# A 32-byte tile that moves the weights, the FFN activations and the incoming buffers in SBUF

## The chip, the cores and the metric
The kernel runs on all eight cores of one Trainium2 chip. The metric is the device time of one execution in microseconds, that of the slowest core. The 2048 rows of the input are divided, 256 to a core, and every core reads all weights; the cores exchange nothing.

## The reference
For every row of `x` (2 x 1024 rows of 512) the reference computes a layer norm and then two branches, and multiplies them:

```python
xn = _layernorm(x, axis=-1)
# branch s (the "B" weights, F = 1248): local Taylor terms plus a gated FFN
approx_up = xn @ up_w.T
delta = xn @ gate_w.T - local_point
approx_out = approx_up @ local_approx_output.T
for idx in range(6):
    m = idx + 1
    dterm = exp(log(abs(delta)) * m - discount_factor[idx])   # signed for odd m
    approx_out += (dterm * approx_up [* keep if m > 4]) @ fuse_weight[:, :, idx].T
s = approx_out + (silu(xn @ ffn_gate_w.T) * (xn @ ffn_up_w.T)) @ ffn_down_w.T
# branch g (the "A" weights, FF = 1792): integers in -1..1 with float scales
g = silu((silu(xn @ gate_w.T) * (xn @ up_w.T)) @ down_w.T)
out = x + s * g
```

## The kernel before
Everything is laid out by hand, one instruction stream per engine and a semaphore for every hand-over; the order is written out. Each of the 24 "units" is one slice of 128 hidden columns of an FFN: 14 units of A and 10 of B, in the order of the string `ORDER` (line 32).

**Number formats.** The kernel keeps float32 accuracy by splitting each float32 into a high part in fp32r and a low part that holds the rest (`xhi`/`xlo`, `whi`/`wlo`, `hhi`/`hlo`, `thi`/`tlo`, `fhi`/`flo`, `lhi`/`llo`). A product is three passes: high by high, high by low, low by high. The A weights are small integers: their gate and up parts are held in fp16 (`wint`) and are multiplied by `xhi16` and `xlo16`, two passes; their down part (`wdown`) is in fp32r and takes two passes.

**What TensorE reads.** A matmul has a stationary operand of 128x128, loaded by LDWEIGHTS (PEld in the profile), and a moving operand of up to 512 columns. There are two kinds here:
- The first layers (`times`, line 518, and `some`, line 523): the weights are stationary, and the moving operand is x, 256 columns of `xhi`, `xlo`, `xhi16` or `xlo16`. An A unit has 16 of them, all fp16, a B unit 24, all fp32r.
- The second layers (`down`, line 608; `taylor`, line 616; `last_down`, line 624): `hhi`, `hlo`, `thi` or `tlo` are stationary, and the moving operand is a row of weights (`wdown`, `whi`, `wlo`, `fhi`, `flo`), 512 columns for most, and 256 columns for the 24 at the very end, which divide the last result into halves.

**Order on TensorE.** 23 matmuls on a zeroed fp16 tile (`idle`) run first while the inputs arrive. Then come eight transposes of xn, the local products and unit 0, and then for each unit u `gate_up(u)` and `down(u - 2)`; at the end the Taylor products, the last `down` and the 24 short ones. `gate_up(u)` waits for `s_free` to reach u, which is h of unit u - 2, and for its weights; `down(u - 2)` waits for `hlo` of unit u - 2.

**The other engines.** SyncE issues all DMAs. ScalarE makes the high parts, SiLU and `wdown`; VectorE makes the low parts, `wint`, h and the Taylor terms. The 22 MB of weights come through `raw`, six slots of 6,144 bytes in each partition.

**Where tiles lie.** `sb(...)` takes the tiles one after the other from the bottom of SBUF, each rounded up to 32 bytes. In the built program `xrow` begins at byte 16,512 of each partition, and `xn`, `xhi`, `xlo`, `xhi16`, `xlo16` follow it; each begins at a remainder of 0 by 128. Behind them stand six small tiles of 224 bytes in all (`bn` to `unused`), and everything behind these begins at a remainder of 96:

| tile | start before | by 128 | start after | by 128 |
|---|---|---|---|---|
| xn | 20,608 | 0 | 20,608 | 0 |
| xhi, xlo | 24,704, 28,800 | 0 | 24,704, 28,800 | 0 |
| xhi16, xlo16 | 32,896, 34,944 | 0 | 32,896, 34,944 | 0 |
| ident, idle | 37,216, 37,728 | 96 | 37,248, 37,760 | 0 |
| raw | 38,240 | 96 | 38,272 | 0 |
| wint, wdown | 75,104, 83,296 | 96 | 75,136, 83,328 | 0 |
| whi, wlo | 91,488, 116,064 | 96 | 91,520, 116,096 | 0 |
| lhi, llo | 144,736, 148,832 | 96 | 144,768, 148,864 | 0 |
| fhi, flo | 167,264, 181,600 | 96 | 167,296, 181,632 | 0 |
| h32, hhi, hlo | 200,288, 202,336, 205,408 | 96 | 200,320, 202,368, 205,440 | 0 |
| thi, tlo | 212,576, 219,744 | 96 | 212,608, 219,776 | 0 |

All steps inside these tiles (128, 256 or 512 elements) are multiples of 128 bytes, so each operand that TensorE reads has its tile's remainder.

Of the kernel before, what the change touches and what calls it, by code (L numbers as in the profile page):

```python
# [6 lines left out]
P = 128  # L7
F32 = mybir.dt.float32
# [56 lines left out]
def build(nc, x, wA, wB, wlocal, wfuse, vec, dscale, out):  # L65
    with ExitStack() as ctx:
        def sb(name, shape, dt):
            return ctx.enter_context(nc.sbuf_tensor(name, shape, dt))
# [11 lines left out]
        xlo = sb("xlo", [P, KT, ROWS], F32R)  # L80
        xhi16 = sb("xhi16", [P, KT, ROWS], F16)
        xlo16 = sb("xlo16", [P, KT, ROWS], F16)
        bn = sb("bn", [P, RT, 6], F32)
        mv = sb("mv", [P, RT, 2], F32)
        negm = sb("negm", [P, 1], F32)
# [615 lines left out]
```

## Time and profile before

| | |
|---|---|
| median of 3 runs | 106.52 us (106.27 to 108.0) |
| the profiled execution | 106.08 us |
| its span on the slowest core (0) | 104.3 us |
| spans of the eight cores | 103.5 to 104.3 us |
| granted TensorE clock | 0.995 to 1.000 |
| TensorE matmul busy | 99.2 us, 95% |
| TensorE weight load busy | 85.4 us, 82% |
| VectorE busy | 72.3 us, 69% |
| ScalarE busy | 52.9 us, 51% |
| DMA | 22.67 MB, mean 217 GB/s |

The span is the time from the first to the last instruction on a core; the remaining 1.8 us of the profiled execution lie around it. Matmuls are pipelined, so the duration of one (273 ns for 256 columns) is longer than the distance from one to the next. What a matmul costs in a full stream is that distance: the difference between the starts of two rows divided by the matmuls between them.

### The profile page before, as it was taken

The numbers are of one execution on the slowest core, as the hardware profiler recorded it, in microseconds if no ns is written. First come the engines' busy times: TensorE is split into PE (matmuls) and PEld (weight loads), VectorE is DVE, ScalarE is ACT, GpSimd is POOL, SyncE is SP. The second block draws the span as 40 slices with busy tenths as digits, with TensorE's granted clock in tenths as the row PEclk, the third lists the DMA queues.
The fourth block names the chain that finished last, engine by engine and source line by source line (L and its number), as shares of the span: only waits on it lengthen the run. The fifth ranks groups of instructions, "written<-read, shape, count | busy, mean of one in ns | idle before, by whom it ended". The sixth has DMA issues, their size and how long they took to land.

```text
span 104.3 us, 1888 instructions; the slowest of 8 cores (103.5 to 104.3 us)
## 1 busy us (share of the span) xinstructions
PE 99.2 (95%) x689; PEld 85.4 (82%) x689; DVE 72.3 (69%) x153; ACT 52.9 (51%) x114; POOL 5.9 (6%) x15
## 2 busy tenths in 40 slices
PE   5999969999999999999999999999999999999980
PEld 4759969978978988898789898889887889888870
DVE  0596789729983997985795965497577796512571
ACT  5185775619444649654863773646556734230000
POOL 2092700000000000000000000000000000000000
PEclk9999999999999999999999999999999999999999
DMA  2978999999999999999999999996000000000202
GB/s 37 288 155 231 284 348 306 324 324 347 338 313 325 295 324 331 343 310 349 336 329 349 321 333 335 338 310 224 39 0 0 6 0 0 3 0 0 101 7 94
DMA packets 6344, 22.67 MB, mean 217 GB/s; under 512 B 832, under 2 KB 1344, under 8 KB 6336
## 3 DMA queue, kind: packets, MB, share of 16 engines
q1 hardware_dynamic: 6336, 22.57, 67.4%
q8 instruction: 5, 0.08, 0.3%
q14 instruction: 3, 0.02, 0.1%
HBM read 22.04 MB, written 0.52 MB: 216 GB/s over the span
## 4 chain that ended last, share of the span: by engine, by line
PE 83%; DMA 10%; DVE 1%; SPq 1%; ACT 1%; issue 0%; DVEq 0%
PE gate L518 24%; PE turned L608 24%; PE up L518 24%; DMA raw<-in_wB 7%; PE turned L616 7%; DMA xrow<-in_x 3%; PE up L616 1%; PE gate L616 1%; SPq L214 1%; DVE wlo L381 1%; PE turned L624 1%; ACT whi L292 1%; DVE late L493 0%; SPq L220 0%; DVE xn L508 0%
## 5 line engine op out<-in xcount | busy, mean ns | idle before, releaser
L381 DVE TENSOR_TENSOR wlo<-raw,whi 128x512 fp32r<-128x512 f32 x30 | 19.8, 686 | 6.6 <-ACT whi L292 6.3
L331 ACT ACTIVATE hhi<-h 128x256 fp32r<-128x256 f32 x24 | 10.0, 417 | 24.3 <-DVE h L459 24.2
L292 ACT ACTIVATE whi<-raw 128x512 fp32r<-128x512 f32 x30 | 17.7, 620 | 5.5 <-DMA raw<-in_wB 5.4
L608 PE MATMUL turned<-wdown,hhi 128*128 128x512 f32 x28 | 11.7, 417 | 0.0
L608 PE MATMUL turned<-wdown,hlo 128*128 128x512 f32 x28 | 11.0, 393 | 0.0
L459 DVE SCALAR_TENSOR_TENSOR h<-up,vecs,sg 128x256 f32<-128x256 f32 x14 | 6.7, 481 | 6.0 <-PE up L518 4.9
L472 DVE TENSOR_TENSOR hlo<-h,hhi 128x256 fp32r<-128x256 f32 x24 | 10.0, 418 | 1.0 <-ACT hhi L331 1.0
L389 DVE TENSOR_SCALAR wint<-raw 128x1024 f16<-128x1024 int32 x14 | 9.6, 683 | 0.0
L285 ACT ACTIVATE wdown<-raw 128x512 fp32r<-128x512 int32 x14 | 8.6, 617 | 0.0
L518 PE MATMUL gate<-xhi,wint 128*128 128x256 f16 x56 | 8.5, 275 | 0.0
L518 PE MATMUL up<-xlo,wint 128*128 128x256 f16 x56 | 8.4, 273 | 0.0
L518 PE MATMUL gate<-xlo,wint 128*128 128x256 f16 x56 | 8.4, 273 | 0.0
L518 PE MATMUL up<-xhi,wint 128*128 128x256 f16 x56 | 8.4, 273 | 0.0
L518 PEld LDWEIGHTS gate<-xhi,wint 128*128 128x128 f16 x56 | 4.4, 98 | 4.1 <-DVE h L459 2.5
L324 ACT ACTIVATE sg<-gate,vecs 128x256 f32<-128x256 f32 x14 | 6.5, 462 | 2.4 <-PE gate L518 2.4
L608 PE MATMUL turned<-whi,hhi 128*128 128x512 f32 x18 | 7.6, 421 | 0.0
L518 PEld LDWEIGHTS gate<-xhi,whi 128*128 128x128 f32 x40 | 5.9, 188 | 1.7 <-issue 1.0
L518 PE MATMUL gate<-xhi,whi 128*128 128x256 f32 x40 | 6.5, 284 | 0.8 <-DVE wlo L381 0.8
L608 PE MATMUL turned<-wlo,hhi 128*128 128x512 f32 x18 | 7.1, 394 | 0.0
L608 PE MATMUL turned<-whi,hlo 128*128 128x512 f32 x18 | 7.1, 392 | 0.0
L459 DVE SCALAR_TENSOR_TENSOR h<-up,sg 128x256 f32<-128x256 f32 x10 | 4.2, 422 | 3.6 <-PE up L518 3.5
L518 PE MATMUL gate<-xlo,whi 128*128 128x256 f32 x40 | 6.3, 280 | 0.0
(122 smaller groups left out, 189.5 us busy)
## 6 DMA issues: line engine op xcount, KB each, us to landing
raw<-in_wA SPq DMA_DIRECT2D x14, 768.0 KB, 13.1
raw<-in_wB SPq DMA_DIRECT2D x7, 768.0 KB, 12.8
raw<-in_wB SPq DMA_DIRECT2D x9, 256.0 KB, 8.1
fraw<-in_wfuse SPq DMA_DIRECT2D x3, 512.0 KB, 16.3
xrow<-in_x SPq DMA_DIRECT2D x2, 256.0 KB, 3.1
lraw<-in_wlocal SPq DMA_DIRECT2D x2, 128.0 KB, 3.3
lraw<-in_wlocal SPq DMA_DIRECT2D x1, 256.0 KB, 5.4
fraw<-in_wfuse SPq DMA_DIRECT2D x1, 256.0 KB, 11.7
```

The costliest lines, as they stand in the source:

```text
L214: sp.dma_start(target(u)[:, PARTS[p]], source(u)[:, PARTS[p]]).then_inc(s_part[u][p], 16)
L285: act.activation(wdown[:, a % WD, :], raw[:, u % RAW, DOWN].bitcast(I32), ACT.Copy).then_inc(s_wdown, 1)
L292: act.activation(whi[:, b % WB, PARTS[p]], raw[:, u % RAW, PARTS[p]], ACT.Copy).then_inc(s_whi[p], 1)
L324: act.activation(sg[:, u % 2, :], banks(u)[0][:, 0:ROWS], ACT.Silu, scale=vecs[:, GSC + NTH[u]:GSC + NTH[u] + 1] if ORDER[u] == "A" else 1 ...
L331: act.activation(hhi[:, u % HB, :], h32[:, u % 2, :], ACT.Copy).then_inc(s_hhi, 1)
L381: dve.tensor_tensor(wlo[:, b % WB, part], raw[:, u % RAW, part], whi[:, b % WB, part].bitcast(F32), ALU.subtract).then_inc(s_wlo[p], 1)
L389: dve.tensor_scalar(wint[:, a % INTS, :], raw[:, u % RAW, 0:2 * CW].bitcast(I32), 1.0, None, ALU.mult)\
L459: dve.scalar_tensor_tensor(out=h32[:, u % 2, :], in0=banks(u)[1][:, 0:ROWS], scalar=vecs[:, USC + NTH[u]:USC + NTH[u] + 1] if ORDER[u] == ...
L472: dve.tensor_tensor(hlo[:, u % HB, :], h32[:, u % 2, :], hhi[:, u % HB, :].bitcast(F32), ALU.subtract)\
L518: ins = pe.matmul(bank[:, 0:ROWS], w[:, k * P:(k + 1) * P], rows[:, k, :], start=(first and k == 0), stop=(final and k == KT - 1))
L608: ins = pe.matmul(acc[i][:, :], h[:, u % HB, i * P:(i + 1) * P], w, start=(n == 0 and p == 0), stop=(last and p == len(passes) - 1))
L616: ins = pe.matmul(bank, a[:, m, rows], w[:, m, cols], start=(start and m == terms[0] and p == 0), stop=(final and m == terms[-1] and p == 2))
```

## The change
One tile of 32 bytes per partition that nothing reads or writes is taken behind `xlo16`. All tiles that are taken later begin 32 bytes further on. No instruction is added, removed or moved: the five engines have the same instructions, in the same order, with the same waits.

```diff
         xhi16 = sb("xhi16", [P, KT, ROWS], F16)
         xlo16 = sb("xlo16", [P, KT, ROWS], F16)
+        trail = sb("trail", [P, 8], F32)
         bn = sb("bn", [P, RT, 6], F32)
         mv = sb("mv", [P, RT, 2], F32)
```

## Rows read from the trace of the kernel before

**Rows 1.** The page's head, its busy times, and clock and DMA in 40 slices.

```profile
span 104.3 us, 1888 instructions; the slowest of 8 cores (103.5 to 104.3 us)
PE 99.2 (95%) x689; PEld 85.4 (82%) x689; DVE 72.3 (69%) x153; ACT 52.9 (51%) x114; POOL 5.9 (6%) x15
...
PEclk9999999999999999999999999999999999999999
DMA  2978999999999999999999999996000000000202
```

**Rows 2.** The page's chain that ended last: shares of the span by line.

```profile
PE gate L518 24%; PE turned L608 24%; PE up L518 24%; DMA raw<-in_wB 7%; PE turned L616 7%; DMA xrow<-in_x 3%; PE up L616 1%; PE gate L616 1%; SPq L214 1%; DVE wlo L381 1%; PE turned L624 1%; ACT whi L292 1%; DVE late L493 0%; SPq L220 0%; DVE xn L508 0%
```

**Rows 3.** The same chain in order of time: start us, us, what.

```profile
4.96 7.73 DMA raw<-in_wB
...
12.71 0.64 ACT whi L292
...
14.31 1.64 PE gate L518 x12
...
26.33 1.40 PE up L518 x12
27.73 1.39 PE turned L608 x6
29.12 0.89 PE gate L518 x8
...
88.30 1.83 PE turned L608 x8
90.13 4.76 PE turned L616 x21
...
100.81 0.37 PE up L624 x3
```

**Rows 4.** Waits of engines: who waited for whom, us, times, longest.

```profile
PE gate L518 <- DVE wlo L381: 0.8, 1, 0.8
```

**Rows 5.** Timeline of all engines around the start of a unit.

```profile
66.51 0.48 DVE L459 SCALAR_TENSOR_TENSOR h<-up,vecs,sg 128x256 f32<-128x256 f32 x1 [1.78 <-PE up L518]
...
67.24 0.61 PE L518 MATMUL gate<-xhi,wint 128*128 128x256 f16 x4
```

**Rows 6.** Timeline of PE: fp16 matmuls of an A unit.

```profile
67.69 0.60 PE L518 MATMUL gate<-xlo,wint 128*128 128x256 f16 x4
68.12 0.60 PE L518 MATMUL up<-xhi,wint 128*128 128x256 f16 x4
```

**Rows 7.** Core 7: timeline of the last idle matmuls, then a window's busy times and clock.

```profile
4.22 1.05 PE L514 MATMUL gate<-idle 128*128 128x256 f16 x8
```

```profile
4.30:5.20 0.90, 0.90 (x9) 0.62 (x7) 0.87 (x4) 0.39 (x2) 0.00 (x0) 1.00 0.82 151
```

**Rows 8.** Timeline of PE near the end: fp32r matmuls, 256 columns of weights moving.

```profile
99.20 0.28 PE L624 MATMUL gate<-whi,hhi 128*128 128x256 f32 x1
99.32 0.28 PE L624 MATMUL gate<-whi,hlo 128*128 128x256 f32 x1
```

**Rows 9.** Timeline of PEld: two loads at the start of down, then four of a first layer.

```profile
68.89 0.19 PEld L608 LDWEIGHTS turned<-whi,hhi 128*128 128x128 f32 x1
69.00 0.19 PEld L608 LDWEIGHTS turned<-whi,hlo 128*128 128x128 f32 x1
...
71.21 0.54 PEld L518 LDWEIGHTS gate<-xhi,wlo 128*128 128x128 f32 x4
```

**Rows 10.** Groups by line: VectorE on tiles at 96, and at 0.

```profile
L381 DVE TENSOR_TENSOR wlo<-raw,whi 128x512 fp32r<-128x512 f32 x30 | 19.8, 686 | 6.6 <-ACT whi L292 6.3
L500 DVE TENSOR_TENSOR xn<-xn,xrow 128x512 f32<-128x512 f32 x2 | 1.4, 692 | 0.1
```

**Rows 11.** Windows: PE, PEld, DVE, ACT, POOL busy us, PEclk, DMA share, GB/s.

```profile
80.00:89.00 9.00, 9.00 (x69) 8.00 (x69) 6.64 (x14) 4.97 (x12) 0.00 (x0) 1.00 0.01 3
90.00:98.00 8.00, 8.00 (x37) 6.64 (x36) 2.67 (x4) 1.23 (x2) 0.00 (x0) 1.00 0.00 2
```

## The prediction

> **What bounds the kernel now.** I read the page's head first [rows 1]: TensorE's matmuls are busy 95% of a 104.3 us span at the full granted clock (2.4 GHz in all 40 slices), VectorE 69%, ScalarE 51%, and DMA is nearly idle in the last third. Then the chain that ended last [rows 2]: lines 518, 608, 616 and 624 of TensorE hold some 83% of the span. In order of time [rows 3] it runs through the arrival of B weights until 12.69 us, two short steps on ScalarE and VectorE, and from 14.31 us through TensorE alone until 100.81 + 0.37 = 101.18 us. The waits show one stop of TensorE of 0.8 us for `wlo` [rows 4], before 14.31 us, and none later. So the kernel is as long as its head (14.3 us), plus a gapless stream of matmuls, plus 3.1 us behind it. The change moves no instruction. It can only act by the price of a matmul, a weight load, a VectorE or ScalarE operation, or a DMA.
>
> **The price of a matmul, by where its operands lie.** 106.7 ns is 256 columns at 2.4 GHz, 213.3 ns is 512.
> - fp16, x moving (remainder 0), weights stationary (96): four starts span 68.12 - 67.69 = 0.43 us [rows 6], some 109 ns each, 2.4 more than the columns.
> - fp16, both operands at 96: the idle matmuls of core 7, at full clock: (1.05 - 0.273) / 7 = 111 ns [rows 7], 0.273 being the duration of the last one (four take 0.60 us [rows 6], of which three steps of 109 are 0.33). So fp16 pays nothing that I can see for a moving operand at 96.
> - fp32r, x moving (0), weights stationary (96): 1.40 / 12 = 116.7 ns [rows 3].
> - fp32r, weights moving (96), h stationary (96), 256 columns: 99.32 - 99.20, 120 ns [rows 8].
> - The same with 512 columns: 4.76 / 21 = 226.7 ns at the end [rows 3], 1.39 / 6 = 232 in the middle and 1.83 / 8 = 229 at 88.3 us [rows 3].
>
> 120 ns is 288 cycles of 2.4 GHz, 226.7 ns is 544: in both sizes **the columns plus 32 cycles**. 32 columns of fp32r are 128 bytes. That is what a read would cost that fetches its operand in pieces of 128 bytes and takes 32 cycles for each: 2,048 bytes from remainder 96 touch 17 pieces instead of 16, 1,024 bytes touch 9 instead of 8. fp16 uses half the bytes a cycle, so the additional piece can hide, as rows 7 say. And a fixed surcharge of fp32r is excluded: with x moving from 0 the distance is 280 cycles, below 288, in a busier stage.
>
> **The sum.** If so, the change takes the additional piece away.
> - Long matmuls. 14 A units have 4 and nine B units 6 in `down`: 110. Taylor and the last down have 33 + 3. The new price is bounded below by the columns, 213.3 ns. I take 215.8, the columns and the 2.4 ns that fp16 pays [rows 6]: 226.7 - 215.8 = 10.9 ns each, 146 x 10.9 = 1.59 us.
> - The 24 short ones at the end: x at remainder 0 shows 116.7, now 120: 3.3 ns, 0.08 us.
> - The middle's additional 4.6 ns (line 608 holds 24% of 104.3 us, 231.3 ns each) goes with activity on the other engines. From 80 to 89 us DMA is at 0.01 and VectorE at 6.64 of 9 us, from 90 to 98 VectorE is at 2.67 of 8 [rows 11], and the price is 229 in the one and 226.7 in the other. I leave it in; if it goes too, 110 x 4.6 = 0.5 us more.
> - fp32r first layers: 216 matmuls behind 14.3 us. Their moving operand stays at 0, so by the above it is not what makes 116.7 out of 109. The weight load is: a load begins as the matmul before it begins; two loads with room ahead are 0.11 us apart [rows 9], and in the stream four take 0.54 us, or (0.54 - 0.19) / 3 = 117 apart. I cost these at zero. The other bound is that a load from remainder 0 is short enough for the matmul to bind: 116.7 - 109.2 = 7.5 ns, 216 x 7.5 = 1.62 us, and 24 x 7.5 = 0.18 at the end.
> - fp16 first layers: zero; 109 is already the columns plus what is left anyhow.
> - VectorE and ScalarE: 686 ns on tiles at 96 and 692 on tiles at 0, same size and operation [rows 10]: zero. They are hidden behind TensorE in any case.
> - DMA into `raw`: its destination moves too. It ends the head (7.73 us in rows 3); nothing here shows its price by where it writes. The nearest row is the spread of the spans of cores that run the same program and differ in what arrives when, 103.5 to 104.3 us [rows 1]; I bound it by half of that, 0.4 us either way, and take zero, the middle.
> - Cover. Does the stream stay gapless? A unit gets shorter by at most 6 x 16 = 96 ns. h of unit u - 1 ends at 66.51 + 0.48 = 66.99 while unit u begins at 67.24 [rows 5], and unit u needs only h of unit u - 2, a unit earlier. VectorE's load rises from 69% to 71%. Nothing is late.
>
> Sum: 1.59 + 0.08 = **1.67 us**, 106.08 - 1.67 = 104.41 us by the profiled execution. The median of the runs is 0.44 us above that execution; I predict 104.6 for the median.
>
> TensorE: Matmul & The Clock Gate (the Trainium skill, "Wait — 56ns, not 53.3ns?") gives the distance as N / 2.4 GHz + 2.5 ns whatever the operands. By that rule nothing could be won here, as no matmul would be above 215.8. The trace agrees for fp16 (109) and disagrees for fp32r with weights moving (226.7 and 120).
>
> **Rivals.**
> 1. *Nothing changes.* The 32 cycles could belong to something else in which the second layers differ from the first: the stationary h, or the banks written. For it: all fp32r rows at 96 are of these layers, so operand and role are not separated in this trace. Against it: the short ones at the end cost 120 in a bank of the first layers, where x as the moving operand cost 116.7. Gain 0: 106.3. SBUF — State Buffer (the Trainium skill, "Specifications (TRN2)") speaks for this rival: it gives lines of 16 bytes, and 32 bytes more change nothing in how 16-byte lines are met, as both 96 and 0 are multiples of 16. No row here shows a cost per 16 bytes.
> 2. *The weight load gains as well.* An fp32r load is 512 bytes from 96, five pieces for four. If its latency falls by 7.5 ns, the first layers drop to 109. Gain 1.59 + 24 x 10.9 / 1000 (0.26) + 1.62 = 3.47 us: 102.8, and 102.3 with the middle's 0.5. For it: load and matmul bind each other to within 8 ns. Against: two loads already follow each other at 110 with the weights at 96, which is the pace that the matmul would ask for.
> 3. *Equal remainders collide* (slower). What costs could be that both operands of a matmul start at the same remainder: 96 and 96 give 120, 0 and 96 give 116.7. After the change all are 0 and 0. The 146 + 24 stay as they are, and the 216 first-layer ones rise by 3.3 ns: +0.71 us, 107.0. It is beyond 2% only if the fp16 ones suffer too: 216 + 224 matmuls have to cost 4.8 ns more each to reach 2.1 us. Against it: idle fp16 matmuls with both at 96 cost 111 [rows 7].
>
> **How the numbers follow.** 2% (about what a measurement of this kernel can tell from no change) is 2.1 us, or 104.4 us. Forecast (1.67 us, or up to 2.2 with the middle): 0.44, of which a quarter ends beyond 2%, 0.11. Nothing: 0.21. Load as well: 0.21. Equal remainders: 0.08, of which 0.02 beyond 2%. Something that I have not named, such as an arrival in the head, 0.06, of which 0.02 faster and 0.02 slower. Faster by over 2%: 0.11 + 0.21 + 0.02 = 0.34; slower: 0.04; within: 0.62. The range runs from 102.3, which holds nearly all of rival 2, to 106.6, which holds rival 1.
>
> **What would show each step.** In the chain, lines 616 and 624 at 215.8 ns instead of 226.7 (21 matmuls in 4.53 us, not 4.76), and line 608 near 220. The twelve of line 518 in fp32r at 1.40 us say that the load binds them; at 1.31 rival 2 holds; at 1.44 rival 3. The eight in fp16 stay at 0.87 to 0.89. If the short ones at the end stay at 120 while the long ones fall, the pieces are a wrong picture. If all rows stand as they were, rival 1. A new wait of TensorE for h or `wlo` behind 15 us would refute the cover.

## The result, and the profile after

The change is **slower by 0.7%**: 107.24 us (median of 9 runs) against 106.45 us (9 runs), ratio 1.0070 (95% interval 1.0036 to 1.0104); the ratio leaves out the slow runs, two of nine of each kernel, that show a lower granted clock on some cores or lie over 1.5% above the fastest. In a second timing (e12 below), on a chip where every core of both kernels was granted a clock of about 0.97 to 0.98, it was 1.0040 (1.0017 to 1.0062). The forecast was 104.6 us, in 102.3 to 106.6.

The page of the changed kernel, its head, busy times, clock and DMA, answers to [rows 1]:

```profile
span 105.3 us, 1888 instructions; the slowest of 8 cores (104.1 to 105.3 us)
PE 100.1 (95%) x689; PEld 86.3 (82%) x689; DVE 72.5 (69%) x153; ACT 53.1 (50%) x114; POOL 6.2 (6%) x15
...
PEclk9999999999999999999999999999999999999999
DMA  1969999999999999999999999997000000000202
```

The same count of instructions and the same clock, but TensorE is busy 0.9 us longer on the slowest core. That was core 0 before and is core 1 now; the mean over the eight cores went from 98.99 to 99.65 us, 0.65 more. The chain that ended last, in order of time (start us, us, what), answers to [rows 3]; all line numbers behind the new tile are one higher:

```profile
2.10 6.16 DMA lraw<-in_wlocal
...
25.53 1.44 PE gate L519 x12
26.97 1.44 PE up L519 x12
28.41 1.38 PE turned L609 x6
29.79 0.89 PE gate L519 x8
...
89.34 1.84 PE turned L609 x8
91.18 4.76 PE turned L617 x21
...
100.78 1.08 PE up L617 x9
```

Only one kind of row has moved. Twelve fp32r matmuls of the first layers take 1.42 to 1.44 us in the stream, and took 1.40 or 1.41. The eight in fp16 are at 0.89 as before, six long ones at 1.38 (1.39), the 21 Taylor ones at 4.76 (4.76), the nine short ones at 1.08. In the timeline of PE near the end the short ones are still 120 ns apart, as in [rows 8]:

```profile
100.25 0.28 PE L625 MATMUL gate<-whi,hhi 128*128 128x256 f32 x1
100.37 0.28 PE L625 MATMUL gate<-whi,hlo 128*128 128x256 f32 x1
```

Taken over all eight cores, from the start of one matmul to the start of the next (means in ns; in `down` the first step behind an fp16 group, 313 ns in both kernels, is left out):

| | before | after |
|---|---|---|
| fp32r first layers, 256 columns | 116.9 | 119.6 |
| fp16 first layers, 256 columns, typical | 109 | 109 |
| `down`, 512 columns | 230.7 | 230.8 |
| Taylor, 512 columns | 226.7 | 226.7 |
| short ones at the end, 256 columns | 119.6 | 119.6 |

A second measure is useful for the experiments. **The stretch** from the start of the first `down` to the end of the last matmul has no wait in it on most cores and is the same there to a few hundredths: 80.91 to 81.06 us before, mean 80.95; 81.38 on seven cores after, 81.67 on one. It holds seven B units, 168 fp32r first-layer matmuls: 168 x 2.7 ns = 0.45 us, and 0.43 is found. The other 96 stand ahead of the first `down`; there some of their cost hides behind arrivals, and it is 0.26 us at most. The mean over the cores of the time until the first `down` went from 19.74 to 20.02 us, but single cores vary by more (19.28 to 20.21, and 19.65 to 20.84). 0.43 + 0.28 is 0.71 us, of the 0.76 by which the mean span rose (103.83 to 104.59).

### The profile page after: what moved, and what is told of

It reads as the page before. It is cut to its first block, busy times and chain, and to the rows that moved or that the text cites. A ratio compares the mean times of both kernels' runs of the same rounds, so it can differ in the third digit from the quotient of the medians.

```text
span 105.3 us, 1888 instructions; the slowest of 8 cores (104.1 to 105.3 us)
## 1 busy us (share of the span) xinstructions
PE 100.1 (95%) x689; PEld 86.3 (82%) x689; DVE 72.5 (69%) x153; ACT 53.1 (50%) x114; POOL 6.2 (6%) x15
## 4 chain that ended last, share of the span: by engine, by line
PE 88%; DMA 6%; SPq 1%; POOL 1%; DVE 1%; issue 0%
PE up L519 26%; PE gate L519 25%; PE turned L609 24%; PE turned L617 7%; DMA lraw<-in_wlocal 6%; PE gate L524 1%; PE up L617 1%; PE gate L617 1%; SPq L211 1%; POOL llo L270 1%; PE turned L625 1%; PE up L524 0%; DVE late L494 0%; DVE xn L509 0%; SPq L213 0%; POOL lhi L267 0%
## 5 line engine op out<-in xcount | busy, mean ns | idle before, releaser
L519 PE MATMUL up<-xlo,whi 128*128 128x256 f32 x40 | 6.4, 283 | 0.0
L519 PE MATMUL up<-xhi,wlo 128*128 128x256 f32 x40 | 6.4, 283 | 0.0
```

Of the source, the lines that this page charges most:

```text
L519: ins = pe.matmul(bank[:, 0:ROWS], w[:, k * P:(k + 1) * P], rows[:, k, :], start=(first and k == 0), stop=(final and k == KT - 1))
```

## The experiments

Theory R: what counts is how the start of the moving operand lies to the start of the stationary one. Theory W: weights loaded from remainder 0 are slow. Theory M: the prediction's own, a moving operand off remainder 0 costs a piece more. "Distance" below is the moving start minus the stationary start, by 128: 32 before and 0 after for the first layers; 0 in both for the second layers.

**e1: pairs of remainders, TensorE alone.**

```diff
+            for s in stat:          # stationary at 0, 32, 64, 96
+                for m in mov:       # moving at 0, 32, 64, 96
+                    stream(m, s, 256)   # 14 matmuls, a weight load each
```

> TensorE alone: streams of 14 matmuls, each with its own weight load, of 256 fp32r columns, for each pair of a moving tile at remainder 0, 32, 64 or 96 by 128 (mova to movd) and a stationary tile at 0, 32, 64 or 96 (stata to statd), then 512 and 128 columns, then fp16. The reference's result is not computed. Theory R (the relation decides: equal remainders cost more): the four pairs with equal remainders 120 ns from start to start, the twelve others 116.7 or less. Theory W (the place of the weights alone decides; from 0 a load takes longer): all four with stata 120, whatever moves. Theory M (a moving operand off 0 costs an additional piece of 128 bytes): all with mova below the others. At 512 columns R says 226.7 for equal remainders and less for others; M says 216 for mova alone; if a fixed 32 cycles belong to long fp32r matmuls, all are 226.7. fp16: 109 everywhere.

The timeline of PE, one row per stream of 14:

```profile
20.34 1.76 PE L76 MATMUL acc<-movc,stata 128*128 128x256 f32 x14
21.94 1.82 PE L76 MATMUL acc<-movd,stata 128*128 128x256 f32 x14
23.59 1.84 PE L76 MATMUL acc<-mova,statb 128*128 128x256 f32 x14
25.28 1.83 PE L76 MATMUL acc<-movb,statb 128*128 128x256 f32 x14
...
36.86 1.80 PE L76 MATMUL acc<-mova,statd 128*128 128x256 f32 x14
```

Less the last one's 0.28 and divided by 13, 1.76 us is 114 ns and 1.84 is 120. Means over the cores: distance 0: 118.3 to 119.0 (the very first stream, in which the clock still rose, left out); distance 32: 116.9 to 118.2; 64: 114.7 to 117.9; 96: 118.2 to 119.8. At 128 columns fp32r cost 111 to 112 once settled. W is out, as stata is both among the cheapest and not. M is out, as mova is among the dearest. The expected split into 120 and 116.7 did not come: the distances overlap, and equality is not what makes the dearest pairs here; 96 is as dear. Nor does the distance alone fix the price: movc with stata stood at 113 to 114 for its whole stream, while statc of e9 below, which lies 64 bytes by 512 behind its moving tile just as stata does behind movc, is at 117 to 118. fp16 cost 109 to 110 with both at 0 and with 32 between. At 512 columns the eight pairs tried were at 232 to 234, none at 226.7; why is the question of e9 to e11.

**e2: x moved to the weights' old remainder.**

```diff
+        gap_xhi = sb("gap_xhi", [P, 24], F32)
         xhi = sb("xhi", [P, KT, ROWS], F32R)
...
+        gap_bn = sb("gap_bn", [P, 8], F32)
         bn = sb("bn", [P, RT, 6], F32)
```

> The kernel before with x moved to a remainder of 96 too (96 bytes ahead of xhi, 32 behind xlo16), the weights left at 96: equal remainders again, but 96 and 96. R: the fp32r first layers at 120 ns instead of 116.7, twelve in 1.44 us and not 1.40, ratio to before 1.007, as the change. W: the weights are where they were before, so 116.7 and ratio 1.000. M (moving operand off 0): at 120 for an additional piece, ratio 1.007 too; e3 tells it from R.

Price 119.6 ns, stretch 81.38 us on seven cores, as the change. Chain in order of time:

```profile
25.87 1.44 PE gate L520 x12
27.31 1.44 PE up L520 x12
28.76 1.38 PE turned L610 x6
30.13 0.89 PE gate L520 x8
```

W falls. The ratio was 1.0011 (0.9977 to 1.0045), lower than the same rows gave in the change; e12 and e13 return to it.

**e3: the change's 32 bytes ahead of x.**

```diff
+        gap_xhi = sb("gap_xhi", [P, 8], F32)
         xhi = sb("xhi", [P, KT, ROWS], F32R)
```

> The change's 32 bytes put ahead of xhi instead of behind xlo16: the weights at 0 as after the change, x at 32. R: remainders differ, 116.7 ns, ratio to before 1.000. W: 120 ns, ratio 1.007. M: x off 0, 120 ns, ratio 1.007.

Price 117.0, stretch 80.91 to 80.99 us on seven cores (one 81.88), ratio 1.0002 (0.9957 to 1.0048):

```profile
25.29 1.41 PE gate L519 x12
26.70 1.40 PE up L519 x12
28.10 1.39 PE turned L609 x6
29.49 0.89 PE gate L519 x8
```

The weights, `raw`, `ident` and all activations lie where the change puts them; x alone is elsewhere, and the loss is gone from the prices and the stretch (the interval of the times alone would still allow 0.4%). M and W both fall: x off 0 and weights at 0 are no loss, as long as they stay 32 apart. With e2 this shows that for the first layers of this kernel it is the relation, not either place.

**e4: the stationary operands of the second layers moved.**

```diff
+        gap_hhi = sb("gap_hhi", [P, 8], F32)
         hhi = sb("hhi", [P, HB, ROWS], F32R)
```

> The kernel before with 32 bytes ahead of hhi: x at 0, weights at 96, and hhi, hlo, thi, tlo (stationary in the second layers) at 0 instead of 96. R: the 24 short fp32r ones at the end fall from 120 to 116.7 (nine in 1.05 us and not 1.08); if the 512-column ones have the collision in their price too, 226.7 falls to 223.4 or less and 146 of them give 0.5 us (ratio 0.995), or to 216, 1.6 us (ratio 0.985). If long ones hide it: ratio 1.000 (0.08 us less). W: hhi at 0 is slower or the same: never faster.

```profile
88.28 1.87 PE turned L609 x8
90.15 4.90 PE turned L617 x21
...
98.55 1.06 PE gate L617 x9
```

A miss for the simple form of R. With a distance of 96 the long ones became dearer, Taylor 233.3 ns for 226.7 and `down` 232.3 for 230.7, the short ones a little cheaper (118.4 for 119.6). The stretch is 81.23 us on five cores, 0.28 more. For 512 columns a distance of 0 was the good one.

**e5, e6: the other distances for the first layers.** The change's tile, larger:

```diff
-        trail = sb("trail", [P, 8], F32)
+        gap_bn = sb("gap_bn", [P, 24], F32)     # e5; [P, 16] in e6
```

> The change's tile made 96 bytes instead of 32: x at 0, all behind it at 64. The stretch from the first down matmul to the last matmul is the same to 0.05 us on nearly all cores of a run, 80.95 us before and in e3, 81.38 in the change and in e2, so it is compared. R (what counts is how far apart the two operands start, by 128; the weights one quarter ahead is bad, zero apart is bad for 256 columns): the moving x starts 64 from the weights; in e1 pairs 64 apart cost 114.7 to 117.9, so 80.9 us or less, ratio 0.995 to 1.000. Equality alone counts (simple R): exactly 80.95. Theory S (multiples of 64 collide too): 81.38, ratio 1.006.

> The tile made 64 bytes: x at 0, all behind it at 32, so that x starts 96 after the weights by 128 (the order of the two is the other way round than before, where it starts 32 after). Simple R: 116.9 ns and a stretch of 80.95 us. Distance counts: pairs with 96 cost 118.2 to 119.8 in e1, so 119 ns or more and a stretch of 81.3.

e5, distance 64: 116.4 ns, `down` 229.0, stretch 80.75 to 80.85 us on five cores, ratio 0.9975 (0.9940 to 1.0010). e6, distance 96: 118.3 ns, stretch 81.06 to 81.10 on five. "Equality alone" falls, since 96 costs 1.4 ns more than 32.

The 116.4 is a mean over all 264 first-layer matmuls in fp32r, 115.5 ahead of the first `down` and 116.9 in the stretch, where before had 116.9 too (168 of them take 19.64 us in both). So the stretch of e5 isn't shorter by its first layers. It is shorter by `down` behind fp32r first layers, 36 matmuls in 8.21 us against 8.35, although these have their operands at the same distance from each other as before. A group of four before, then one of four and the last eight of e5 (1.83 us before, in [rows 3]):

```profile
73.35 0.93 PE turned L608 x4
```

```profile
74.53 0.91 PE turned L609 x4
...
89.47 1.81 PE turned L609 x8
```

The steps within such a group of four were 230, 235, 231, 239 ns before, and are 227, 227, 227, 230 in e5 (medians). So a group's price also depends on what TensorE did just ahead of it; how is not shown.

**e7: distance 32 for the second layers.** As e4 with 96 bytes (`[P, 24]`).

> The kernel before with 96 bytes ahead of hhi: hhi, hlo, thi, tlo at 64, weights at 96, which move 32 after them. Simple R's reverse for long matmuls (equal is the best at 512 columns, as e4 says: 233.3 against 226.7): 233 for Taylor and a stretch of 81.2. Distance counts: 32 after, the best but one for 256 columns: short ones at 117, long ones between 223 and 234.

```profile
89.34 1.87 PE turned L609 x8
91.21 4.92 PE turned L617 x21
...
99.65 1.06 PE gate L617 x9
```

Taylor 234.4 ns, `down` 233.0, short ones 117.6, stretch 81.39 to 81.46 us on six cores, more than the 81.2 expected. One and the same distance is among the best for 256 columns and the worst seen for 512.

**e8: remainder 0 again, the other half of 256.** The change's tile with 160 bytes.

> The change with a tile of 160 bytes instead of 32: all behind x at a remainder of 0 by 128 again, but at the other half of 256. If the remainder by 128 is what counts: 119.6 ns and 81.38 us as the change. If a larger period counts (256 or more): something else, 116.9 ns and 80.95 us if it is the half that collides.

119.1 ns and 81.31 to 81.36 us: near the change (119.6 and 81.38) and far from 116.9. For the first layers 128 bytes are the main period, with 0.5 ns beside it.

**e9: the map, TensorE alone.**

```diff
+        stat = [sb("stat" + chr(97 + d), [P, P + 8], F32R) for d in range(16)]
...
+            for t in stat:
+                stream(t, 256, 12)
+            for t in stat:
+                stream(t, 512, 8)
```

> TensorE alone again, one moving tile and sixteen stationary tiles (stata to statp), each 32 bytes further on by 512 than the one before, the same one in every matmul of a stream: stata, state, stati, statm at a distance of 0 by 128, statb, f, j, n at 96, statc, g, k, o at 64, statd, h, l, p at 32 (moving start minus stationary start). 256 columns first, then 512, then 192 to 448 columns for stata, statb, stati and statm. The reference's result is not computed. If the distance by 128 alone counts: sets of four equal prices, at 256 columns about 119.6 for 0, 118.3 for 96, 116.4 for 64, 116.9 for 32; at 512 columns 226.7 for 0 and 233 to 234.4 for 96 and 32. If the place by 512 counts as well: the four of a set differ; stati (256, as in the kernel's Taylor products) gives 226.7. Over the columns: if a collision of the load with the moving read is what costs, the surcharge over the columns is a fixed 13 to 20 ns from 256 to 512 columns, as one load of 109 ns runs beside each matmul whatever its length; at 192 columns (80 ns) the load alone sets some 117.

```profile
21.30 1.57 PE L48 MATMUL acc<-move,statd 128*128 128x256 f32 x12
22.70 1.60 PE L48 MATMUL acc<-move,state 128*128 128x256 f32 x12
...
45.39 2.03 PE L48 MATMUL acc<-move,statd 128*128 128x512 f32 x8
...
54.69 1.98 PE L48 MATMUL acc<-move,stati 128*128 128x512 f32 x8
56.51 2.02 PE L48 MATMUL acc<-move,statj 128*128 128x512 f32 x8
```

statd is the best one at 256 columns, (1.57 - 0.28) / 11 = 117, and not at 512, (2.03 - 0.39) / 7 = 234; stati is 120 at the one once it has settled and, alone of all, (1.98 - 0.39) / 7 = 227 at the other. Means over the cores, by the stationary tile's place (0 is where the moving tile starts; the second half is 256 bytes on):

| stationary start | 0 / 256 | 32 / 288 | 64 / 320 | 96 / 352 | 128 / 384 | 160 / 416 | 192 / 448 | 224 / 480 |
|---|---|---|---|---|---|---|---|---|
| 256 columns | (first) / 119.1 | 118.4 / 118.3 | 117.7 / 117.7 | 117.3 / 117.3 | 120.0 / 120.0 | 119.2 / 119.2 | 117.9 / 118.0 | 118.0 / 117.9 |
| 512 columns | 231.7 / 226.7 | 233.6 / 232.6 | 233.7 / 233.7 | 233.0 / 233.0 | 232.8 / 232.7 | 232.6 / 232.7 | 229.9 / 229.9 | 233.4 / 233.3 |

Two readings. The map repeats after 256 bytes, but for the first column at 512. It does not give the kernel's prices to better than 1 to 2 ns: the first layers have their weights at 224 by 256 before, where the map has 118 for their 116.9, and in e8 at 128, where it has 120.0 for 119.1. And the prices swing with no other engine at work: a stream at 512 columns with the stationary tile at 64 went 236, 231, 236, 231 ns on every core. Over the columns the surcharge does not grow with the bytes: 320 columns (133.3 ns at 2.4 GHz) cost 146 to 149, 384 (160) cost 173 to 177, 448 (186.7) cost 203 to 206, 512 (213.3) cost 227 to 234, so 13 to 20 ns each. At 192 (80 ns) it is 109 to 111, where the load binds. A surcharge that comes once per matmul, with its weight load, fits; one per piece of the moving operand does not, as 320 columns are 1,280 bytes and 512 are 2,048.

**e10, e11: the map tried in the kernel.** As e4 with 128 and with 256 bytes.

> The kernel before with 128 bytes ahead of hhi: hhi, hlo, thi, tlo stay at a remainder of 96 by 128, the distance to the moving weights stays 0 by 128, but is 128 by 512 instead of 256. By 128 alone: nothing changes, 226.7 ns and 80.95 us. If the place by 512 counts for long matmuls: Taylor at up to 232, as two equal ones at 384 were in e1 (232.1), and a stretch of up to 81.5.

> The same with 256 bytes ahead of hhi: distance 0 by 512. By 128 alone: nothing changes. If the place by 512 counts: a price of its own; where both streams start on the same place nothing says yet whether it is below or above 226.7.

```profile
88.56 1.85 PE turned L609 x8
90.42 4.88 PE turned L617 x21
```

```profile
88.73 1.83 PE turned L609 x8
90.56 4.76 PE turned L617 x21
```

The first fence is e10: Taylor 232.5 ns, stretch 81.11 to 81.19 on six cores. The second is e11: 226.7 ns, 80.92 to 80.95 on five. So at 512 columns a shift by 128 bytes costs 5.8 ns and a shift by 256 nothing: the period is 256 there, and "by 128 alone" falls for long matmuls. That stata, a multiple of 256 from its moving tile like stati and like e11, was at 231.7 in e9 is the exception. Its eight went 233, 233, 236, 224, 231, 236, 228, 232 on one core, and within a few ns the same on the others. In e8 the last eight `down` matmuls, at a distance of 256, went 232, 233, 236, 224, 231, 236, 228, 233 on one core, nearly the same figures; the first Taylor step behind them was 231, and all later ones were 226 or 227. So the 231.7 fits a stream of eight that had not yet come to rest; a longer one from stata was not tried. The Taylor products of e10, on the other hand, never come to rest: in 21 matmuls they go through 232, 231, 232, 228, 230, 233, 241 three times.

**e12 to e14: the times once more, on one chip.** The change, e2 and e5 again, unchanged.

> The change again, beside e13 and e14 on one chip. Its stretch is 0.43 us longer than before, and of the 96 fp32r matmuls ahead of the first down those behind no wait cost 2.7 ns more too, up to 0.26 us: 0.4 to 0.7 us in all, ratio 1.004 to 1.0065. If the first timing was right as it stands: 1.007.

> e2 again: its rows price every matmul as the change does (119.63 and 119.60 ns), and its stretch is 81.38 us as well, yet its ratio was 1.0011 (0.9977 to 1.0045) where the change had 1.007. If the matmuls set the time: the same ratio as e12 within 0.2%. If something else in the change, such as the place of raw or ident, took part: e12 above e13 again by 0.5%.

> e5 again: a stretch of 80.76 us on undisturbed cores, 0.19 us less than before and 0.62 less than the change. Ratio to before 0.998, and 0.6% below e12.

The change 1.0040 (1.0017 to 1.0062), e2 1.0047 (1.0026 to 1.0068), e5 1.0011 (0.9973 to 1.0048). The change and e2 are alike, so nothing is left for `raw` and `ident`; e2's first 1.0011 was low within what such timings scatter. The expected 1.004 to 1.0065 is met. e5, with the shortest stretch, could not be told from before in either timing, nor was it 0.6% below e12: no layout tried beats the kernel before by a measurable amount. The stretch of 80.76 us expected of e14 did not come either, as the clock was lower: the mean over the cores is 82.34 us in e12 and e13 and 81.77 in e14, 0.57 less where 0.62 was expected.

## Why the prediction was wrong, point by point

- **What bounds the kernel**: right. TensorE's stream has no wait in it before or after, and the stretch moved by what the prices of its matmuls moved by (0.45 us worked out, 0.43 found).
- **The columns plus 32 cycles as a piece of 128 bytes more**: the step that failed. It carried 1.59 us for 146 long matmuls and 0.08 us for 24 short ones. Both gained nothing: with the moving operand at 0, they stand at 226.7 and 120 as at 96. The two exact figures (288 and 544 cycles) looked like a law; they are the prices at one relation of the starts, 0 by 256. Moving the stationary operand alone gave 233.3 (e4), 234.4 (e7) and 232.5 (e10), and e9 a surcharge that does not follow the bytes.
- **"A fixed surcharge of fp32r is excluded"**: the row used for it (116.7 with x moving) was real, but what set it apart was not that x starts at 0. It was that x and the weights start 32 apart (e2 against e3). In the trace of before, place and relation could not be told apart; e2 or e3 would have been needed to see it.
- **From the profiled execution to the median**: 104.41 us plus the stated 0.44 is 104.85, not 104.6. The rivals start from 106.3 where the median of before was 106.52; from there rival 3's 0.71 would be 107.2. This changes no conclusion.
- **First layers at zero**: mis-sized with the wrong sign. 216 x 2.7 ns = 0.58 us is the loss where zero stood, with up to 48 x 2.7 = 0.13 more from the fp32r matmuls ahead of 14.3 us on cores where TensorE does not wait there. That the weight load binds them is not shown: where the columns are few, so that the load sets the pace, a step is 109 to 112 ns (e1 at 128 columns, e9 at 192), below the 116.9 here, and a surcharge of 13 to 20 ns also stands at 512 columns, where the load has room.
- **Rival 3 came nearest**: +0.71 us for equal remainders, 107.0 us, with a chance of 0.08. That the relation of the two starts counts was right, and 3.3 ns was near the 2.7 measured, with some luck: it was the difference between two kinds of layers. It was put low because fp16 with both operands at 96 cost 111 [rows 7]. But fp16 is blind to the relation (109 to 110 in e1 at 0 and at 32 apart), so that row said nothing about fp32r, whose moving read takes twice the bytes (1,024 per partition in 117 ns, against 512 in 109). As a rule rival 3 is false too: a distance of 96 costs 118.3 without being equal (e6), and e4 shows long matmuls dearer once the remainders differ.
- **Rival 2's price** (a load that is faster from 0): not seen; no first-layer row fell, and four loads in the stream take 0.54 to 0.55 us, as before.
- **The middle's 4.6 ns as the activity of other engines**: wrong. TensorE alone shows prices of 230 to 236 (e9), e5 has groups of four at 227 to 230 with the other engines doing the same work, and in the kernel the last eight `down` matmuls come to rest at 227 within the group: starts at 88.14, 88.38, 88.61, 88.84, 89.06, 89.29 us are 240, 230, 230, 220, 230 ns apart, to 10 ns. Groups of four or six are mostly over before that. Why a stream takes some matmuls to come to rest is not shown.
- **VectorE, DMA and cover at zero**: nothing speaks against it. e3 has `raw` and all that lies behind `xlo16` where the change has them, at ratio 1.0002, with 0.5% left open either way; and no wait of TensorE was added.

TensorE: Matmul & The Clock Gate (the Trainium skill, "Step-by-step: what each phase is for") says that TensorE has two independent read ports into SBUF, so that loading the next weights takes no bandwidth from the running matmul. The runs agree for fp16, at 109 to 110 ns for either distance tried. For fp32r they do not: with the columns, the sizes and the instructions unchanged, the distance between the two operands' starts moved the price from 116.9 to 119.6 ns at 256 columns and from 226.7 to 234.4 at 512. The measurement decides. That the two reads meet in the memory is the reading that fits these runs; no run here looks into the memory, so it is argued and not shown. By the 16-byte lines of SBUF — State Buffer (the Trainium skill, "Specifications (TRN2)"), which stood beside rival 1, all these shifts, all multiples of 16, would change nothing; they changed the price by up to 3.4%.

## What to carry to other kernels

In this kernel a tile's address is a parameter of an fp32r matmul, and it works mainly as a relation between the two operands, so adding a small tile anywhere between them can move a TensorE-bound kernel by half a per cent; compare versions with that in mind before explaining a change of 0.5% by its purpose. A figure that comes out as a round number of cycles in two sizes is no proof of a mechanism: look for a row that separates an operand's place from its relation to the other, and if the trace has none, give the rival its full chance. Look also whether the row that excludes a rival shares the condition that matters (here the number format).

## What the runs showed of the hardware that I had not expected

- fp32r, 256 columns, in the stretch: distance 32 and 64: 116.9 ns, 96: 118.3, 0: 119.6 (before, e5, e6, change). 512 columns: 0 by 256: 226.7, 128 by 256: 232.5, 96: 233.3, 32: 234.4 (before, e10, e4, e7). Good for one length is bad for the other.
- A group of fp32r matmuls takes several steps to come to rest at its price, and where it starts from depends on what ran ahead of it: at the same distance, groups of four `down` matmuls took 0.93 us before and 0.91 in e5.
- Matmul starts repeat almost to the nanosecond from core to core, although data arrive at different times; the stretch of 81 us is equal on most cores to some hundredths. That makes differences of 0.1 us visible in one profile, where five rounds of timing leave 0.2 to 0.4% open.
